# DMA transposes in the projection stage of a cross-attention and FFN kernel

## The edit

For chunks 1 to 7, ScalarE and VectorE cut ctx and the normalized x in SBUF, token-major, and SyncE issues 8 DMA transposes of 128x512 float16 for each of the two; cT has two buffers, so loops run over pairs of chunks. Chunk 0 is turned by TensorE as before. SyncE's order in a chunk is: load of the next ctx, transposes of this chunk's x, K stores, transposes of the next chunk's ctx, V stores, Q stores. Queries, the relative table and the transposes of probabilities use the identity; the bias operand is read with a step of -1. The V scratch is laid out by token, which makes the store one of whole rows. The K products of a chunk wait for each PSUM bank of the Q products before them, not for all.

```diff
         x_norm = sb("x_norm", [P, TT, D], F32)
+        x_cut = sb("x1_cut", [P, 2, TT, D], F16)
         xT = sb("xT", [P, 2, KT, CH], F16)
-        cT = sb("cT", [P, 2, KT, CH], F16)
+        c_cut = sb("c_cut", [P, 2, TT, D], F16)
+        cT = sb("cT", [P, 2, 2, KT, CH], F16)
...
+            def c_cut_high(c):
+                act.wait_ge(c_loaded, (c + 1) * DMA)
+                if later(c - 1):
+                    act.wait_ge(c_turned, (c - 1) * 2 * TT * DMA)
+                for t in range(TT):
+                    act.copy(c_cut[:, HI, t], c_in[:, t]).then_inc(c_high, 1)
+
+            def x_cut_high(c):
+                if later(c - 1):
+                    act.wait_ge(x_turned, (c - 1) * 2 * TT * DMA)
+                for t in range(TT):
+                    act.wait_ge(x_normed, c * TT + t + 1)
+                    act.copy(x_cut[:, HI, t], x_norm[:, t]).then_inc(x_high, 1)
...
                 if which == 0:
                     if later(c):
-                        pe.wait_ge(product_hi, c * M_CHUNK)
-                        pe.wait_ge(product_lo, c * 2 * TT)
+                        pe.wait_ge(product_hi, c * M_CHUNK - TT + j + 1)
+                        pe.wait_ge(product_lo, c * 2 * TT - TT + j + 1)
                     return
...
-            def rest(c, more):
-
-                if more:
-                    turn_ctx(c + 1)
-                cut_complete(c, x_item(c) if later(c) else FIRST["wq"])
-                project_T(c, 2, 0, xT)
-                if more:
-                    turn_x(c + 1)
-
-            def chunk(c, more):
-                cut_complete(c, ctx_item(c))
-                project_T(c, 0, 1, cT)
-                project_v(c)
+            def chunk(c, buf, more):
+                pe.wait_ge(c_turned, c * 2 * TT * DMA)
+                project_T(c, 0, 1, cT[:, buf])
+                project_v(c, buf)
...
+                pe.wait_ge(x_turned, c * 2 * TT * DMA)
+                project_T(c, 2, 0, xT)
...
-            def chunk(c, more):
+            def chunk(c, buf, more):
                 if more:
-                    sp.wait_ge(turned, ctx_item(c) + KT)
+                    if later(c):
+                        sp.wait_ge(c_low, c * TT)
+                    else:
+                        sp.wait_ge(turned, FIRST["ctx"] + KT)
                     sp.dma_start(c_in[:], ctx_rows[c + 1]).then_inc(c_loaded, DMA)
+                if later(c):
+                    sp.wait_ge(multiplied, c * M_CHUNK)
+                    settle(sp, sp_gate)
+                    sp.wait_ge(x_low, c * TT)
+                    settle(sp, sp_gate)
+                    for part in (HI, LO):
+                        for t in range(TT):
+                            sp.dma_start_transpose(out=xT[:, part, :, t * P:(t + 1) * P], in_=x_cut[:, part, t]
+                                                   ).then_inc(x_turned, DMA)
                 for j in range(TT):
                     sp.wait_ge(product_lo, c * 2 * TT + j + 1)
                     store_cut(sp, c, j, scratch["k"]).then_inc(k_stored, DMA)
+                if more:
+                    sp.wait_ge(c_low, (c + 1) * TT)
+                    if later(c):
+                        settle(sp, sp_gate)
+                    for part in (HI, LO):
+                        for t in range(TT):
+                            sp.dma_start_transpose(out=cT[:, 1 - buf, part, :, t * P:(t + 1) * P], in_=c_cut[:, part, t]
+                                                   ).then_inc(c_turned, DMA)
                 for j in range(TT):
                     sp.wait_ge(product_hi, c * M_CHUNK + TT + j + 1)
                     sp.dma_start(
-                        bass.AP(scratch["v"], (c // half) * (s.H * s.S * s.DK) + ((c % half) * CH + j * P) * s.DK,
-                                [[s.DK, P], [s.S * s.DK, s.H], [1, s.DK]]), v_out[:, j]).then_inc(v_stored, DMA)
+                        bass.AP(scratch["v"], c * (CH * D) + j * (P * D), [[D, P], [1, D]]), v_out[:, j]
+                    ).then_inc(v_stored, DMA)
...
             for p in range(2):
                 load_scores_operands(sp, s, scratch, keep, p, p)
                 load_skew(sp, s, scratch, keep, p, p)
                 load_values(sp, s, scratch, keep, p, p)
-            chunk(NCH - 1, False)
+            chunk(NCH - 1, (NCH - 1) % 2, False)
...
-    sp.dma_start(keep["skew"][:, p], bass.AP(scratch["rel"].tensor, n * s.REL + 1, [[1, P], [1, s.SKEW]])
+    sp.dma_start(keep["skew"][:, p], bass.AP(scratch["rel"].tensor, n * s.REL, [[1, P], [1, s.SKEW]])
...
-    sp.dma_start(keep["v_head"][:, p], bass.AP(scratch["v"], n * s.S * s.DK, [[s.DK, P], [P * s.DK, s.QT], [1, s.DK]])
+    sp.dma_start(keep["v_head"][:, p], bass.AP(scratch["v"], (n // s.H) * (s.S * s.D) + (n % s.H) * s.DK,
+                                                 [[s.D, P], [P * s.D, s.QT], [1, s.DK]])
...
-                        at = S - P - t * P
+                        at = t * P
...
-                            in1=skew[:, p, at:at + S], scale=-1 / SCORE_SCALE, scalar=3e38, op0=ALU.add, op1=ALU.min,
+                            in1=skew[:, p, at:at + S][:, ::-1], scale=-1 / SCORE_SCALE, scalar=3e38, op0=ALU.add, op1=ALU.min,
...
-                                                   probs[:, (t - LAG) % 4, kt * P:(kt + 1) * P], exchange[:])
+                                                   probs[:, (t - LAG) % 4, kt * P:(kt + 1) * P], ident[:])
```

More of the change, by code:

```diff
@@ L116, in project_phase @@
         turned_hi, turned_lo = sem("turned_hi"), sem("turned_lo")
+        x_high, x_low, x_turned, sp_gate = sem("x1_high"), sem("x1_low"), sem("x1_turned"), sem("sp_gate1")
+        c_high, c_low, c_turned = sem("c_high"), sem("c_low"), sem("c_turned")
         multiplied = sem("multiplied")
@@ L138, in project_phase, with in_pairs @@
         W_INDEX = {"wq": 0, "wk": 1, "wv": 2, "wo": 3}
[L140 to L147, removed]
+        def in_pairs(eng, step):
+            with eng.Fori(0, NCH // 2 - 1) as i:
+                step(i * 2 + 1, 1)
+                step(i * 2 + 2, 0)
         weight_src = [io["wq"], io["wk"], io["wv"], io["wo"]]
@@ L161, in _ @@
         def _(pool):
-            ident, exchange = keep["ident"], keep["exchange"]
+            ident = keep["ident"]
             pool.memset(ident[:], 0.0).then_inc(consts_ready, 1)
-            pool.memset(exchange[:], 0.0).then_inc(consts_ready, 1)
             pool.memset(minus_half[:], -0.5).then_inc(consts_ready, 1)
-            pool.wait_ge(consts_ready, 3)
+            pool.wait_ge(consts_ready, 2)
             pool.affine_select(out=ident[:], in_=ident[:], compare_op=ALU.not_equal, fill=1.0, base=0,
                                pattern=[[-1, P]], channel_multiplier=1).then_inc(consts_ready, 1)
[L170 to L174, removed]
+            pool.wait_ge(consts_ready, 3)
+            pool.tensor_copy(keep["ident_b"][:], ident[:]).then_inc(consts_ready, 1)
             def chunk(c):
@@ L233, in _ @@
             weight_high("wk")
-            turned_high(ctx_item(0), cT)
+            turned_high(FIRST["ctx"], cT[:, 0])
             project_high(0, 0, [0, 1])
@@ L238, in _ @@
             project_high(0, 1, [0])
-            turned_high(x_item(0), xT)
+            turned_high(FIRST["x"], xT)
+            c_cut_high(1)
             project_high(0, 1, [1])
@@ L263, in _ @@
             rest(0, True)
-            with act.Fori(1, NCH - 1) as c:
-                chunk(c, True)
+            in_pairs(act, lambda c, buf: chunk(c, True))
             chunk(NCH - 1, False)
@@ L299, in normalize @@
                 if later(c):
-                    dve.wait_ge(turned, FIRST["x"] + KT if isinstance(c, int) and c == 1 else SETUP + c * T_CHUNK)
+                    if isinstance(c, int) and c == 1:
+                        dve.wait_ge(turned, FIRST["x"] + KT)
+                    else:
+                        dve.wait_ge(x_low, (c - 1) * TT)
                 for t in range(TT):
@@ L310, in turned_low, with c_cut_low, x_cut_low @@
                                       ALU.subtract).then_inc(turned_lo, 1)
+            def c_cut_low(c):
+                for t in range(TT):
+                    dve.wait_ge(c_high, (c - 1) * TT + t + 1)
+                    dve.tensor_tensor(c_cut[:, LO, t], c_in[:, t], c_cut[:, HI, t], ALU.subtract).then_inc(c_low, 1)
+            def x_cut_low(c):
+                for t in range(TT):
+                    dve.wait_ge(x_high, (c - 1) * TT + t + 1)
+                    dve.tensor_tensor(x_cut[:, LO, t], x_norm[:, t], x_cut[:, HI, t], ALU.subtract).then_inc(x_low, 1)
             def project_low(c, which, tiles=range(TT)):
@@ L320, in _ @@
             weight_low("wk")
-            turned_low(ctx_item(0), cT)
+            turned_low(FIRST["ctx"], cT[:, 0])
             project_low(0, 0, [0, 1])
@@ L326, in _ @@
             normalize(0)
-            turned_low(x_item(0), xT)
+            turned_low(FIRST["x"], xT)
+            c_cut_low(1)
             weight_low("wq")
@@ L341, in rest @@
```

(88 more changed lines are left out.)

21 lines of the change are left out of this document (10 added, 11 removed).

## The computation

```python
# x, ctx: (4, 1024, 512) f32; 16 heads of 32; mask (4, 1, 1024, 1024), all true here
def attention(q, k, v, mask, w_q, w_k, w_v, w_o, rel_emb):
    query, key_, value = heads(q @ w_q.T), heads(k @ w_k.T), heads(v @ w_v.T)
    scores = einsum('bhqd,bhkd->bhqk', query, key_) / sqrt(32)
    rel_pos = arange(S)[:, None] - arange(S)[None, :] + (S - 1)
    scores = where(mask, scores + rel_emb[rel_pos].transpose(2, 0, 1)[None], -1e9)
    return merge(einsum('bhqk,bhkd->bhqd', softmax(scores), value)) @ w_o.T

def ffn(x, w1, b1, w2, b2):           # 8 experts, 512 tokens each, 512 -> 2048 -> 512
    h = gelu(einsum('etd,edf->etf', tokens, w1) + b1[:, None, :])
    return einsum('etf,efd->etd', h, w2) + b2[:, None, :]

x = x + attention(layernorm(x), ctx, ctx, mask, w_q, w_k, w_v, w_o, rel_emb)
x = x + ffn(layernorm(x), w1, b1, w2, b2)
```

## Baseline

| what | us |
|---|---|
| measured, median of 3 runs | 2098.79 (2096.38 to 2099.74) |
| the profiled execution's own time | 2096.3 |
| its span | 2094.4 |
| PE busy in the span | 2040.7 (97%) |
| DVE busy | 1472.3 (70%) |
| ACT busy | 1259.4 (60%) |
| POOL busy | 242.6 (12%) |

### Profiler output for the unedited kernel

One profiled execution on the slowest core, in us unless ns is written; L12 is line 12 of the kernel. 1 busy time (PEld: TensorE's weight loads), 2 busy tenths in 40 slices (PEclk: granted clock), 3 DMA queues, 4 the chain that ended last, 5 costly groups with the idle time before them and its releaser, 6 DMA issues. The chain is left out here.

```text
span 2094.4 us, 44232 instructions
## 1 busy us (share of the span) xinstructions
PE 2040.7 (97%) x14306; PEld 1157.4 (55%) x14306; DVE 1472.3 (70%) x2467; ACT 1259.4 (60%) x2135; POOL 242.6 (12%) x415
## 2 busy tenths in 40 slices
PE   7999999999999999999999999799999999999999
PEld 4555546666666666666666666444444444444444
DVE  5755538888888888888888888666465555645452
ACT  4333339999999999999999999533233232323221
POOL 1100001121111112111111211200000000000000
PEclk9999999999999999999999999999999999999999
DMA  7665664433333333333334333355343534635210
GB/s 215 192 176 159 155 191 151 127 107 104 114 121 104 106 126 105 104 118 116 104 108 124 106 103 102 117 187 185 121 146 105 154 114 143 179 111 162 81 41 20
DMA packets 292300, 267.12 MB, mean 128 GB/s; under 512 B 182736, under 2 KB 233040, under 8 KB 292176
## 3 DMA queue, kind: packets, MB, share of 16 engines
q1 hardware_dynamic: 272208, 220.97, 35.2%
q0 software_dynamic: 20032, 45.30, 6.9%
HBM read 216.20 MB, written 42.47 MB: 124 GB/s over the span
## 5 line engine op out<-in xcount | busy, mean ns | idle before, releaser
L867 DVE CUSTOM_DVE_ANT_0 biased<-ps_attend,skew 128x1024 f32<-128x1024 f32 x512 | 619.4, 1219 | 123.1 <-PE ps_attend L960 110.0
L904 ACT ACTIVATE probs<-biased,neg_max 128x1024 f32<-128x1024 f32 x512 | 590.3, 1153 | 71.1 <-DVE neg_max L867 53.3
L977 PE MATMUL ps_attend<-exchange,probs 128*128 128x128 f32 x4096 | 553.2, 275 | 22.6 <-ACT probs_T L917 12.8
L977 PEld LDWEIGHTS ps_attend<-exchange,probs 128*128 128x128 f32 x4096 | 472.5, 141 | 161.7 <-ACT probs_T L917 46.3
L1187 ACT ACTIVATE hidden<-ps_feed,b1T 128x512 f32<-128x512 f32 x128 | 87.9, 687 | 494.4 <-PE ps_feed L1356 494.3
L1356 PE MATMUL ps_feed<-xT,w_cut 128*128 128x512 f16 x1536 | 349.8, 379 | 2.6 <-DVE xT L1247 1.4
L1366 PE MATMUL ps_feed<-w_cut,h_cut 128*128 128x512 f16 x1536 | 349.8, 379 | 0.0
L917 ACT COPY probs_T<-ps_attend 128x512 f32<-128x512 f32 x576 | 324.1, 574 | 15.2 <-PE ps_attend L977 15.2
L960 PE MATMUL ps_attend<-k_parts,q_parts 128*128 128x512 f16 x1024 | 308.7, 383 | 4.4 <-issue 3.7
L883 DVE COPY probs_T<-ps_attend 128x512 f32<-128x512 f32 x448 | 304.6, 680 | 1.3 <-PE ps_attend L977 1.2
L940 PE MATMUL ps_attend<-probs_T,v_head 128*32 128x256 f32 x4096 | 273.7, 385 | 0.6 <-DVE o_head L856 0.6
(11 more groups left out here) (86 smaller groups left out, 1488.4 us busy)
## 6 DMA issues: line engine op xcount, KB each, us to landing
weights_in<-in_w SPq DMA_DIRECT2D x128, 512.0 KB, 4.8
skew<-rel_scratch SPq DMA_DIRECT2D x64, 960.0 KB, 4.8
q_parts<-q_scratch SPq DMA_DIRECT2D x128, 128.0 KB, 2.6
k_parts<-k_scratch SPq DMA_DIRECT2D x128, 128.0 KB, 2.8
c_in<-in_ctx SPq DMA_DIRECT2D x8, 1024.0 KB, 5.9
x_in<-in_x POOLq DMA_DIRECT2D x8, 1024.0 KB, 7.8
k_scratch<-qk_cut SPq DMA_DIRECT2D x32, 256.0 KB, 3.4
v_scratch<-v_out SPq DMA_DIRECT2D x32, 256.0 KB, 4.4
```

Of the source, the lines that this page charges most:

```text
L867: dve.tensor_tensor_reduce(out=biased[:, t % 4], in0=ps[:, 2 * (t % 2):2 * (t % 2) + 2].rearrange("p b k -> p (b k)"), in1=skew[:, p, at:a ...
L904: act.activation(probs[:, unit % 4], biased[:, unit % 4], ACT.Exp, bias=neg_max[:, col:col + 1], scale=-1.0, accum_out=row_sum[:, par, uni ...
L977: ins = pe.transpose(bank[:, k * P:(k + 1) * P], probs[:, (t - LAG) % 4, kt * P:(kt + 1) * P], exchange[:])
```

## Forecast, written ahead of the run

It took TensorE, without idle time, to bound the projection stage, and SyncE's issue to be the new limit. From 2098.8 us, less 24.4 of transposes, plus waits of 6 and 5, it reached 2085, 8 times in 10 between 2070 and 2103.

## Measured

The edit hardly moved the run time (+0.17%).

The changed kernel took 2100.72 us (median of 12 runs, 2097.53 to 2106.38) against 2098.53 us before (2096.38 to 2100.88). The ratio is 1.0017, with an interval from 1.001 to 1.0024: slower by a little, where a gain of about 14 us had been forecast (2098.8 to 2085). The runs after spread over 8.9 us, those before over 4.5 us. The profiled execution took 2101.03 us, span 2099.1 us, 4.7 us more than before's span.

The account below looks back on a forecast made before the run.

Parts of the forecast that it names:

- What TensorE gave up: Projection stage: two sets of 16 transposes, 1.74 us each, leave TensorE in each of seven chunks, 24.4 us gained.
- 6 for six chunks: Projection loop: 0.5 to 1.5 us of wait on each of six chunks, about 6 us.
- 5 for the last: Last chunk: x transposes behind the first heads' twelve loads land near 26 us, Q due at 20.7, about 5 us.
- SyncE's issues: Projection chunk: 16 transposes, 12 stores and the ctx load take about 30.4 us to issue, barely fitting 31.1.
- the length of a transposing set: Eight DMA transposes take 10.51 us to issue, as in the FFN, applied to the projection stage.
- The ctx transposes: Projection chunk: issued to 28.4 us from a K start, landing at about 31, just at the deadline.
- unmoved: Attention stage: no change in time, with VectorE busy 88% there against TensorE's 98%.
- the argument held for the bias operation: Attention: the bias operation keeps its form and 1219 ns, a step of -1 expected to cost nothing.
- The forecast's rival: Projection stage: transposes issue in 1.9 us, not 1.3, SyncE needs about 40 us per chunk; about 2130 us; slower, 0.14.

## Looking back

### Why the gain did not come

**What TensorE gave up was right.** The forecast took 24.4 us of transposes away from an engine without idle time (14 sets of 1.74 us). They are gone, and what products there are run back to back whenever their operands are there. But TensorE then waited: in the changed kernel's projection stage the stops before products and the products' excess over 10.36 us add up to 27.6 us: 9.2 in chunks 1 and 2, 7.3 before the K products of chunks 3 to 7, 11.1 in the last chunk. The forecast had 11 in all, 6 for six chunks and 5 for the last.

**The main cause: the DMA transposes come too late, stretched by the traffic beside them and, in the last chunk, issued behind the loads.** Between 100 and 240 us the changed kernel's DMA engines are busy 94%, against 63% before, and its transposes end after the products that need them could start. Cutting only the loads of x and mask that travel beside them to a quarter, with the list of issues untouched, took every wait at the K products of chunks 3 to 7 away (7.3 us in the changed kernel's trace) and gave 2091.3 us against 2100.7, 8.6 us less by the ratios to the kernel before. With the last chunk's transposes issued ahead of the first heads' loads, and not behind them, the kernel took 10.7 us less. Moving the twelve stores of a chunk from SyncE to ScalarE gave 2103.1 us: SyncE then had room, but the transposes waited for their cuts and those of ctx went slower. So TensorE waits over SyncE's list, as the forecast had it, and from chunk 3 on the traffic is what makes the list too long.

The step that failed is the size of the loop's wait, and with it that of the last chunk (below). The forecast added SyncE's issues to 30.4 us for a chunk of 31.1 and put 6 us of wait on six chunks. It took the length of a transposing set, 10.51 us for eight, from the FFN, from a stretch in which the DMA engines are half idle, and it counted no gaps between the issues. In the projection stage the sets took 10.4 to 16.7 us, the first round of the list 37.7 us and the others 32.1 to 34.7, gaps of 1.5 us and more included. The ctx transposes, forecast to be issued 28.4 us after the K products start, were issued after 30.2 to 31.9 us from chunk 3 on. The waits before the K products came to 11.7 us, with 3.1 us more inside chunk 1 and 1.7 us of products at a lowered clock.

A sum of DMA work was missing too. In the kernel before the engines are busy 63.4% of 34.57 us, 21.9 us per chunk. With the V scratch laid out by token, as in the change, but without DMA transposes it is 50.8%, 17.6 us. In the changed kernel it is 94.3% of 33.3 us (the mean of the four periods from 96.67 to 229.71), 31.4 us, more than the 31.1 us of products. So the two sets cost 13.8 us of all sixteen engines per chunk, as the profile counts it. Nearly full engines alone don't fix the size of the wait, though: with the relative table stored early they were busy 93%, and in that trace the waits of chunks 3 to 7 came to 3.0 us.

Part of this could be read from the kernel before. Between 1434 and 1442 us its FFN has only transposes in flight (columns of the window: length, then busy time and count of PE, PEld, DVE, ACT and POOL, granted clock, DMA share, GB/s):

```profile
1434.00:1442.00 8.00, 8.00 (x38) 3.63 (x37) 4.51 (x6) 3.27 (x4) 0.00 (x0) 1.00 0.48 98
```

The same stretch in 40 slices of 0.2 us, from the view of the DMA queues (busy tenths, then GB/s):

```profile
DMA  0000799300199710059960009981003996000899
GB/s 0 0 0 0 155 227 207 67 0 0 41 219 216 166 13 0 0 124 223 215 135 0 0 19 206 219 187 25 0 0 83 223 215 132 3 0 5 174 216 211
```

The mean of 98 GB/s holds the pauses between the issues, one per 1.27 us. While a transpose is under way the engines are nearly all busy and move up to 227 GB/s, an estimated 204 at full share (98 / 0.48). Stretches with the loads of the attention's start reach 317 to 375 GB/s at shares of 0.95 to 1.09. The Trainium skill, DMA: Bandwidth & Descriptors, section "Latency and other measured facts", gives 261 GB/s for the DMA transpose with a non-contiguous middle dimension and more for a contiguous one; the float16 tiles of 128x512 stay below that here, and the measurement decides.

Sixteen transposes at this rate are an estimated 9.8 us of all engines (16 x 1.27 x 0.48). With the 21.9 us of the kernel before that gives 31.7 us of 31.1, with the 17.6 us of V by token 27.4 us. The sum would have warned, but with V by token it would still have fitted: beside the other traffic the transposes were counted at 13.8 us, not 9.8.

**The first loop chunks piled up.** The forecast had no term for them. In chunk 1 the relative table's stores, the ctx load, and the loads of x and mask met the first set of x transposes, which took 16.7 us; chunks 1 and 2 lost 9.2 us. Storing the relative table before the Q stores of chunk 0 instead gave 2093.1 us. That set still took 14.4 us and chunks 1 and 2 still lost 5.8, so the gain came in part from the earlier start and in part from shorter waits in later chunks; the rest of the pile-up was not tried.

**The last chunk was seen, and sized at half.** The forecast put 5 us on the x transposes that stand behind the first heads' loads. They started 15.0 us after the K products (the forecast said 13) and took 13.4 us behind the twelve loads of 3.3 MB (it said 10.5). The wait was 8.9 us, and the products behind it took 2.3 us more at a lowered granted clock. With the transposes ahead of the loads the set took 10.39 us, and the kernel 2089.5 us, 10.7 us less than the changed kernel by the ratios.

**The clock had no term.** Behind the stops of 4.2 and 8.5 us the next 48 matmuls took 12.22 and 12.81 us against 10.52: 1.7 and 2.3 us. The granted clock was 0.50, the lower of its two levels (1.2 GHz), from 98.7 to 100.7 us and from 290.8 to 295 us. Between 306 and 316 us, at the start of the attention, its mean was 0.51, against 0.75 before, and the first head took 0.8 us longer.

**Attention was not quite still.** The forecast had it unmoved, and the argument held for the bias operation: 1219 ns with either step, and the kernel with everything but the DMA transposes ran in 2096.6 us against 2097.1. Still every two heads take 31.88 us in the changed kernel and 31.81 before, 2.2 us over sixty heads. The 0.07 us appears where ScalarE starts one exponential of every second head. It was 31.81 again when the stores were moved onto ScalarE, with the same data and the same late last chunk. By elimination it goes with the program text, which no run shows directly. The trace puts the later start down to VectorE's maximum, 0.16 us; why that comes later was not found.

**The other side came from small terms.** The forecast's rival, transposes at 1.9 us each for every chunk and 2130 us in all, was right in kind. In size only the very first set reached it, at 2.1 us each. In the profiled executions 24.4 us were gained and 27.6 us lost in stops and clock. Of that difference 1.3 us is offset, since the kernel before had small stops too and, its transposes aside, got to its first Q products 0.6 us later. So the scores start 1.9 us later, attention adds 3.2 us, and the FFN gives 0.4 us back: 4.7 us slower, and 2.2 us in the medians.

### What to carry to other kernels

Before work goes from a full engine to the DMA engines, sum the DMA engines' busy time per round as you sum the engine's own, from the share in the profile. The transposes' share can be read where they run alone, which gives the least they cost (9.8 us here, counted at 13.8 beside traffic); bytes understate them. Count the gaps between issues, and don't trust undisturbed lengths to the last per cent: a list forecast to fit 31.1 us with 0.7 us to spare took 32 us and more. Look at each place where the list has extra entries, the first round and the last: here they cost 9 and 11 us, each more than the 7.3 us of the rounds between, and the last was cured by putting one set ahead of the loads.

### What the runs showed of the hardware

- DMA transposes of 128x512 float16 within SBUF: 1.27 us each to issue undisturbed, a mean of 98 GB/s at a DMA share of 0.48, up to 227 GB/s while one is under way. In packets they are small: 3,194 packets for 0.78 MB. Beside other traffic a set of eight took up to 16.7 us to issue in the changed kernel, 4.55 us of it for the first transpose.
- With the stores on a second hardware queue the transposes were not faster in sum: the twelve sets of chunks 1 to 6 took 152.3 us in place of 142.7.
- Reading an operand of VectorE's 1024-element operation backwards costs nothing (1219 ns both ways).
- A rewrite elsewhere in the program moved one wait of ScalarE in the attention loop by 0.07 us, the same in five kernels and absent in three.
